# One adaLN transformer block with routed experts: mod rows made once, early loads and masks, two-piece maxima, unrolled loops

## The diff under test

- Set-up makes the four rows `ga`, `sb`, `cb`, `gb` once, with one partition for each batch, and stores them to DRAM at the start of the QKV stage, which loads them into all partitions with five broadcasting DMAs.
- The x, w_qkv and rope loads of the QKV stage, the causal mask, its split halves and the blocks of ones in `k_st` are issued in set-up.
- The stores of the last QKV tile and the loads of group 0 are divided between SyncE and ScalarE.
- The prologue's pieces use the four banks of `ps_s`, two for each of two units in turn, with one VectorE reduction of both pieces.
- In the middle stage ScalarE normalises, the router works on unnormalised exponentials, and VectorE's order is changed. Loops of the middle and shared stages become straight code.

```diff
 setup_stage
+            for u in range(SPB - 1):
+                sp.dma_start(Q["x_in"][:, u, :, :], ...).then_inc(Q["x_loaded"][u], 16)
+            sp.dma_start(Q["wqkv"][:, :, :], ...)   # and cos, sin
+            sp.wait_ge(masks, 2)
+            sp.wait_ge(dve, 4)
+            for half in range(2):
+                for whole, split in ((ident_b, A["ident_2"]), (A["mask_qk"], A["mask_2"])):
+                    for z in range(2):
+                        sp.dma_start(split[z * HROWS:(z + 1) * HROWS, half, :], whole[half * HROWS:(half + 1) * HROWS, :]) \
+                            .then_inc(A["halves_in"], 16)
+        @block.gpsimd
+        def _(pool):
+            pool.memset(A["mask_qk"][:, :], 0.0).then_inc(masks, 1)
...
+            for slot in range(2):
+                for z in range(2):
+                    pool.wait_ge(masks, 2 + 2 * slot + z)
+                    ones = A["k_st"][z * HROWS + 32:(z + 1) * HROWS, slot, 0, :, :]
+                    pool.memset(ones.rearrange("p a t -> p (a t)"), 1.0).then_inc(masks, 1)
...
-            for pair in ((GA, GB), (SB_, CB)):
-                if pair == (SB_, CB):
-                    pe.wait_ge(dve, 8)
-                for b in range(B):
-                    for i, g in enumerate(pair):
-                        for c in range(DC):
-                            last = pe.matmul(ps_g[:, b, i, :], c_rep[:, c * B + b, :], wmod_sb[:, c, g * D:(g + 1) * D],
-                                             start=(c == 0), stop=(c == DC - 1))
-                last.then_inc(products, 1)
+            for half in range(len(MOD_ROWS) // 2):
+                first = MOD_ROWS[2 * half]
+                for c in range(DC):
+                    last = pe.matmul(ps_r[:, 2 * half:2 * half + 2, :].rearrange("b g d -> b (g d)"), c_t[:, c, :],
+                                     wmod_sb[:, c, first * D:(first + 2) * D], start=(c == 0), stop=(c == DC - 1))
+            last.then_inc(products, 1)
 qkv_stage
-            load(0, 0)
-            load(1, 1)
-            load(2, 2)
-            sp.dma_start(wqkv[:, :, :], w_qkv.rearrange("(c p) n -> p c n", p=P)).then_inc(consts, 16)
...
+            sp.dma_start(rows_mod_dram, Q["mod_rows"][:, :, :]).then_inc(mod_io, 16)
+            sp.wait_ge(mod_io, 16)
+            def everywhere(n):
+                return rows_mod_dram[:, MOD_ROWS.index(n), :].unsqueeze(0).to_broadcast([P, B, D])
+            for name, n in (("ga", GA), ("cb", CB), ("sb", SB_)):
+                sp.dma_start(C[name][:, :, :], everywhere(n)).then_inc(mod_io, 16)
+            for half in range(2):
+                sp.dma_start(C["gb"][:, :, :].rearrange("p (b h) d -> p b h d", h=2)[:, :, half, :], everywhere(GB)) \
+                    .then_inc(mod_io, 16)
...
+            act.wait_ge(v_done, NST * TPS + 2)                  # ScalarE, after its last tile
+            store_v(act, B - 1, SPB - 1, (SPB - 1) % 2)
+            act.wait_ge(part3, NST * TPS + TPS)
+            store_qk(act, B - 1, SPB - 1, (SPB - 1) % 2, range(QC // 2, QC))
 attention_stage
-            sp.wait_ge(blank, 2)
-            load_region(0, 0, NQ - 1)
-            sp.wait_ge(init, 1)
-            ... (the eight DMAs of the halves, as now in set-up)
             for slot in range(2):
-                if slot == 1:
-                    sp.wait_ge(pool_own, 4)
-                    load_region(slot, slot, NQ - 1)
-                for r in reversed(range(NQ - 1)):
-                    load_region(slot, slot, r)
+                for r in reversed(range(NQ)):
+                    load_side(sp, slot, slot, r, K_SIDE)
+                    if slot == 1:
+                        load_side(sp, slot, slot, r, Q_SIDE)
                 load_v(slot, slot)
...
+            for r in reversed(range(NQ)):                       # ScalarE
+                load_side(act, 0, 0, r, Q_SIDE)
...
-            for z in range(2):                                  # VectorE
-                ones = k_st[z * HROWS + 32:(z + 1) * HROWS, 0, 0, :, :]
-                v.memset(ones.rearrange("p a t -> p (a t)"), 1.0).then_inc(blank, 1)
+            def early_piece(unit, i):
+                qi, kt, w, _, a, n = unit[0]
+                late = qi >= LATE
+                dst = piece_late[:, a:a + n, :, qi - LATE, kt] if late else piece_rest[:, a:a + n, :, qi, kt]
+                v.wait_ge(early_done, 2 * (i + 1))
+                v.tensor_reduce(dst.rearrange("p n z -> p z n"),
+                                ps_s[:, i % 2, :, 0:n * w].rearrange("p z (n w) -> p z n w", n=n), AX.X, ALU.max) \
+                    .then_inc(early_taken, 1)
...
+            for i, unit in enumerate(UNITS):                    # TensorE
+                if i >= 2:
+                    pe.wait_ge(early_taken, i - 1)
+                pieces([(ps_s[:, i % 2, what.z, :], what) for what in unit], 0, 1, early_done)
 middle_stage
+                    for t in range(TPS):                        # ScalarE
+                        last = act.activation(xn[:, t, :], x1[:, (s + 1) % 2, t, :], ACT.Identity,
+                                              bias=shift[:, t:t + 1], scale=rstd[:, t:t + 1])
+                    last.then_inc(x1_read, 1)
...
+                if has(1):                                      # VectorE's order
+                    shifts(u + 1)
                 if has(0):
                     less_maximum(u)
+                    choose(u)
                 if has(1):
-                    normalise(u + 1, (s + 1) % 2, (s + 1) % RSLOTS, b + (s + 1) // SPB)
-                if has(0):
-                    choose(u)
+                    modulate(u + 1, (s + 1) % RSLOTS, b + (s + 1) // SPB)
-        with engine.Fori(1, B - 1) as b:
+        for b in range(1, B - 1):
 shared_stage
-            with pe.Fori(1, NST // 2) as it:                    # the other four engines likewise
+            for it in range(1, NST // 2):
```

More of the change, by code:

```diff
@@ L131, in block_kernel @@
         )
-        setup_stage(nc, C, ident_dram, cond, wmod, gate_w)
-        qkv_stage(nc, C, x_flat, w_qkv, cos_dram, sin_dram, qk_dram, v_dram)
-        attention_stage(nc, C, qk_dram, v_dram, o_dram)
+        with ExitStack() as front:
+            A = dict(
+                mask_qk=front.enter_context(nc.sbuf_tensor("mask_qk", [P, P], BF16)),
+                ident_2=front.enter_context(nc.sbuf_tensor("ident_2", [P, 2, P], BF16)),
+                mask_2=front.enter_context(nc.sbuf_tensor("mask_2", [P, 2, P], BF16)),
+                k_st=front.enter_context(nc.sbuf_tensor("k_st", [P, 2, HALVES, HG // 2, S], BF16)),
+                halves_in=front.enter_context(nc.semaphore("p0_halves")),
+            )
+            with ExitStack() as first:
+                Q = dict(
+                    cos=first.enter_context(nc.sbuf_tensor("cos", [P, NT, HD], F32)),
+                    sin=first.enter_context(nc.sbuf_tensor("sin", [P, NT, HD], F32)),
+                    wqkv=first.enter_context(nc.sbuf_tensor("wqkv", [P, DC, 3 * D], F32)),
+                    x_in=first.enter_context(nc.sbuf_tensor("x_in", [P, SPB, TPS, D], F32)),
+                    mod_rows=first.enter_context(nc.sbuf_tensor("mod_rows_sb", [B, len(MOD_ROWS), D], F32)),
+                    consts=first.enter_context(nc.semaphore("p0_consts")),
+                    x_loaded=[first.enter_context(nc.semaphore(f"p0_x_loaded{i}")) for i in range(SPB)],
+                )
+                setup_stage(nc, C, Q, A, ident_dram, cond, wmod, gate_w, x_flat, w_qkv, cos_dram, sin_dram)
+                qkv_stage(nc, C, Q, x_flat, rows_mod_dram, qk_dram, v_dram)
+            attention_stage(nc, C, A, qk_dram, v_dram, o_dram)
         middle_stage(nc, C, o_dram, x_flat, w_proj, b_proj, iota_dram, x1_dram, h2_dram, rows_dram,
@@ L327, in qkv_stage @@
         held = sem("p1_held")
-        consts = sem("p1_consts")
-        x_loaded = [sem(f"p1_x_loaded{i}") for i in range(SPB)]
+        mod_io = sem("p1_mod_io")
         const_init = sem("p1_init")
@@ L350, in qkv_stage, with store_v, store_qk @@
         QK_DMAS, V_DMAS = 2 * QC, GPB
+        def store_v(eng, b, s, slot):
+            for hg in range(GPB):
+                row = b * (GPB * S) + (hg * S + s * ST)
+                eng.dma_start(v_dram[ds(row, ST), :].rearrange("(t p) d -> p t d", p=P),
+                              v_out[:, slot, :, hg * HG:(hg + 1) * HG, :].rearrange("p t h w -> p t (h w)")) \
+                    .then_inc(v_stored[slot], 16)
+        def store_qk(eng, b, s, slot, chunks):
+            for c in chunks:
+                side, hc = c // DC, c % DC
+                for half in range(2):
+                    g = b * GPB + (hc * 2 + half)
+                    dst = qk_dram[ds(g, 1), side, :, :, s * ST:(s + 1) * ST]
+                    eng.dma_start(dst.rearrange("o n r t -> r (o n) t"),
+                                  parts[half * 64:half * 64 + 64, slot, :, c, :]) \
+                        .then_inc(qk_stored[slot], 16)
         block = ctx.enter_context(nc.Block())
```

(70 more changed lines are left out.)

167 lines of the change are left out of this document (73 added, 94 removed).

## What the kernel has to compute

```python
mod = (silu(c) @ wmod).reshape(B, 6, 1, -1)
sa, ca, ga, sb, cb, gb = (mod[:, i] for i in range(6))
ga = (2 * (ga >= 0) - 1) * maximum(abs(ga), 0.25)      # gb likewise
h = layernorm(x) * (1 + ca) + sa
x = x + ga * causal_attention(h)                        # 16 heads of 16, rope, w_qkv, w_proj, b_proj
h = layernorm(x) * (1 + cb) + sb
x = x + gb * moe(h)      # softmax router, top 2 of 8 experts (SwiGLU), plus a shared SwiGLU
```

## The kernel as it stood

| what | us |
|---|---|
| median of 3 runs | 3397.8 (3395.02 to 3398.94) |
| profiled execution, its own time | 3396.45 |
| its span | 3394.7 |
| TensorE (PE) busy in the span | 2929.7 (86%) |
| VectorE (DVE) busy | 2576.0 (76%) |
| ScalarE (ACT) busy | 1558.3 (46%) |
| TensorE busy from 0 to 85 us, granted clock 0.82 | 46.36 |
| TensorE busy from 340 to 500 us, granted clock 0.62 | 91.00 |
| VectorE busy from 340 to 500 us | 125.19 |
| TensorE busy from 500 to 2200 us, granted clock 0.98 | 1560.41 |
| TensorE busy from 2270 to 2500 us, granted clock 0.79 | 165.20 |

### One profiled run, no edit

How to read it: one execution, slowest core, us unless ns; L and a number is a source line. 1 busy time by engine, 2 the same in 40 slices (tenths; PEclk the granted TensorE clock), 3 DMA queues, 4 the chain that set the end, 5 groups by cost and what they waited for, 6 DMA issues and landing times. The chain is left out here.

```text
span 3394.7 us, 63091 instructions
## 1 busy us (share of the span) xinstructions
PE 2929.7 (86%) x22564; PEld 1636.2 (48%) x22564; DVE 2576.0 (76%) x4840; ACT 1558.3 (46%) x2096; POOL 882.6 (26%) x1098
## 2 busy tenths in 40 slices
PE   5885479999999999999999996883999999788888
PEld 3553123332333333333333324772888888677776
DVE  3885788899888889888889833765677777566666
ACT  1443046666666666666666672110444444211111
POOL 1775001110111111111111111665233222233333
PEclk8998579999999999999999998775999999899999
DMA  2676311211121211121211104664455445322222
GB/s 69 186 202 175 77 28 50 56 36 46 47 57 47 56 38 44 48 56 47 58 38 44 36 8 116 201 191 161 156 157 161 153 153 158 110 93 93 93 93 74
DMA packets 385872, 315.06 MB, mean 93 GB/s; under 512 B 112636, under 2 KB 372200, under 8 KB 385640
## 3 DMA queue, kind: packets, MB, share of 16 engines
q1 hardware_dynamic: 373352, 278.44, 28.9%
q0 software_dynamic: 12288, 33.57, 3.0%
HBM read 194.27 MB, written 116.92 MB: 92 GB/s over the span
## 5 line engine op out<-in xcount | busy, mean ns | idle before, releaser
L871 ACT ACTIVATE probs<-ps_s 128x1024 f32<-128x1024 f32 (+3 forms) x1280 | 1078.0, 896 | 646.9 <-PE ps_s L1030 646.3
L895 DVE TENSOR_REDUCE piece_rest<-ps_m 128x1 f32<-128x512 f32 (+3 forms) x1344 | 799.8, 646 | 105.2 <-PE ps_m L1005 50.0
L895 DVE TENSOR_REDUCE piece_late<-ps_m 128x1 f32<-128x512 f32 (+2 forms) x960 | 586.5, 666 | 59.8 <-PE ps_m L1005 28.7
L1030 PE MATMUL ps_s<-q_st,k_st 50*128 50x512 bf16 (+7 forms) x5120 | 594.4, 346 | 17.8 <-ACT probs L871 15.2
L1045 PE MATMUL ps_o<-probs,vs 128*32 128x512 f32 (+3 forms) x5120 | 600.6, 541 | 9.2 <-POOL probs L851 7.5
L851 POOL TENSOR_SCALAR_AFFINE_SELECT probs<-probs 128x256 f32<-128x256 f32 x512 | 205.0, 406 | 1522.0 <-ACT probs L871 1516.8
L996 PE MATMUL ps_m<-k_st,q_st 48*128 48x512 bf16 (+3 forms) x2560 | 449.6, 364 | 165.6 <-DVE piece_rest L895 79.2
L996 PEld LDWEIGHTS ps_m<-k_st,q_st 48*128 48x128 bf16 x2560 | 114.6, 93 | 781.6 <-DVE piece_rest L895 386.5
L1030 PEld LDWEIGHTS ps_s<-q_st,k_st 50*128 50x128 bf16 (+1 forms) x5120 | 224.5, 95 | 249.0 <-ACT probs L871 90.8
L1753 ACT ACTIVATE act_g<-ps_g 128x512 f32<-128x512 f32 x117 | 69.9, 597 | 279.2 <-PE ps_u L1845 279.2
L1790 DVE TENSOR_TENSOR hid_f<-act_g,ps_u 128x512 f32<-128x512 f32 x117 | 80.5, 688 | 126.4 <-ACT act_g L1753 126.4
(11 more groups left out here) (226 smaller groups left out, 5016.7 us busy)
## 6 DMA issues: line engine op xcount, KB each, us to landing
qk_parts<-parts SPq DMA_DIRECT2D x128, 192.0 KB, 2.8
k_st<-qk_parts SPq DMA_DIRECT2D x768, 32.0 KB, 1.9
q_st<-qk_parts SPq DMA_DIRECT2D x768, 32.0 KB, 1.9
x_r<-expert_rows SPq DMA_DIRECT2D x39, 512.0 KB, 4.4
expert_made<-made SPq DMA_DIRECT2D x39, 512.0 KB, 2.9
x_in<-in_L_attn_x_dram SPq DMA_DIRECT2D x32, 512.0 KB, 4.5
v_ones<-v_out SPq DMA_DIRECT2D x64, 256.0 KB, 4.7
vs<-v_ones SPq DMA_DIRECT2D x64, 256.0 KB, 3.8
```

The lines of the kernel that those rows point to most:

```text
L871: act.activation(probs[:, u % PSLOTS, 2 * pair:2 * pair + 2, j * P:ST], ps_s[:, pair, :, j * P:ST], ACT.Exp, scale=SCALE).then_inc(exp_don ...
L895: v.tensor_reduce(dst, ps_m[:, bank, 0:n * w].rearrange("p (n w) -> p n w", n=n), AX.X, ALU.max) \
L1030: last = pe.matmul(ps_s[:, pair, z, j * P:ST], k_st[rows, slot, half, pair, kc * P:(kc + 1) * P], q_st[rows, slot, half, pair, qt * ST + j ...
```

## On the chip

New time over old: 0.9747, so faster.

The changed kernel took 3311.6 us (median of 4 runs, 3307.16 to 3317.03) against 3398.37 for the kernel before on the same chip: a ratio of 0.9747, 95% interval 0.9729 to 0.9765, 86.8 us less. The traced execution has a span of 3307.1 us against 3394.7.

The account below looks back on a forecast made before the run. The prediction took the change to act where the kernel is serial (set-up, hand-over, prologue), with TensorE leading the middle stage. Its terms, 28 + 21 + 20 + 9 = 78 us, gave 3320 us, range 3298 to 3345.

Parts of the forecast that it names:

- Set-up: Before QKV: set-up ends near 24 us, QKV's statistics start at once, first norm delayed some 2 us; 28 us saved.
- Hand-over: From QKV to attention: ready ones and masks, two load issuers and divided last stores save 21 us.
- the 18 us for ones, masks and a second issuer: At attention's start: with ones and masks ready and two issuers, first scores come some 18 us sooner.
- The 3 us for the divided last stores: At the end of QKV: dividing the last stores gives 3 us more.
- Prologue: Before attention's first exponential: full units gain 8 us, diagonal units perhaps 9, the 4.09 us load wait goes; 20 us saved.
- Middle stage: Between attention and experts: should hardly move, since TensorE leads and work taken from VectorE is slack; 4 us for loops.
- 4 us for the loop: In the middle stage: straight code instead of loops saves 4 us.
- Shared stage: In the shared stage: 5 us saved.
- The strongest way to the other side: Shared stage stalls on instruction fetch, middle steps 5 us late: 160 us lost, end at 3480; chance of slower 0.04.

## Review

### Why the prediction came out as it did

**Outcome.** The kernel became 86.8 us faster (0.9747); 3320 us was forecast, 3311.6 measured. The main cause is that the serial stretches at the front got shorter: 24.5 us less to the first QKV transposes, 18.6 less from attention's start to its first score, 25.0 less in the prologue of score maxima, 66 us net by the first exponential. A part of each was undone by itself: with the old prologue the stretch from first score to first exponential went from 82.9 back to 104.1 us; with one issuer for the first loads the first exponential came 13.4 us later; with the x and weight loads back in the QKV stage the first transposes came 8.1 us later. What the rows made in four partitions (16.4 us) and the early masks and blocks of ones (13.6) are worth is what these runs leave over; neither was undone alone. That the total lay near the forecast is partly luck: in the pair of traces terms that were too large by 10.6 us (set-up, hand-over, shared stage) stand against terms too small by 21.5 (prologue, attention proper, middle stage).

**Set-up: 28 us forecast, 24.5 measured, right mechanism, wrong size.** The forecast's own terms, statistics at 24 instead of 56.1 us and 2 us lost behind a memset, make 30 and not 28. Set-up was to end near 24 us and ended near 29.5. VectorE's first small operation took 3.41 us instead of 0.28 while GpSimd was filling the blocks of ones, and the row products took 6.16 us. With the x, weight and rope loads back in the QKV stage the first transposes came at 43.9 us instead of 35.8, so early loads carry 8.1 us and 16.4 are left for the rows. GpSimd's memset of the v buffer was to cost 2 us: VectorE's wait ahead of the first norm grew from 1.7 to 3.4. From the first transposes to the last part of q and k the QKV stage itself took 1.1 us longer, with the rows' broadcasts now under it; the cause was not isolated.

**Hand-over: 21 us forecast, 17.8 measured.** Of the two terms the 18 us for ones, masks and a second issuer was right: 18.6, of which 5.0 are the issuer's. The 3 us for the divided last stores were wrong: from the last part made to the next block's start it took 12.5 us against 11.7 before. In the profile after, ScalarE's four v stores took 1.13 us each to issue and its four 192 KB q and k stores 1.78 each, where one queue alone had needed 0.7 to 0.8. While both queues issued they got through 14 stores in 11.7 us, 0.8 us for each, no faster than one queue alone. Loads of 32 KB were issued at 0.46 to 0.48 us each on both queues side by side, as on one alone.

**Prologue: 20 us forecast, 25.0 measured, right mechanism, one term too small.** The terms were 8 us for 48 full units, some 9 for units on the diagonal and 4.1 for a wait for loads, which make 21. A full unit was to go from 1.38 to 1.22 us, the time of one 1024-wide read. One joint reduction does last 1.21 us, but the next starts 1.13 after it, so 48 units give 12.0 us. The wait for the next region's loads is gone, and 8.9 us are left for the diagonal units. With the old buffer and reductions put back 21.2 us were lost; the remaining 3.8 fit the 4.1 us wait.

**Attention proper: nothing forecast, 4.8 us measured.** The change also removed a semaphore increment that GpSimd issued ahead of each of its 512 maskings of a diagonal block, and the forecast passed over it. It lies in the chain from exponential over mask to value product. With it put back alone in attention the stage went from 1594.9 to 1599.6 us, and TensorE's idle time that GpSimd ended went from 1.2 to 7.4 us.

**Middle stage: this step failed.** The forecast said that TensorE leads there, so that work taken from VectorE is slack, and gave 4 us for the loop. It rested on one residual addition, ahead of which VectorE stood idle for 0.99 us. The pair of traces shows 15.7 us, and the new middle stage alone in the kernel before saved 20.8 us (17 to 26). The router's shorter chain alone, two small VectorE operations and three waits fewer in each tile, saved 13.8 us (7 to 17), of which some 2 lie ahead of the stage: VectorE's work was not slack. That TensorE comes last at the addition was right: in the kernel before VectorE was the later one in two of sixteen, by 0.3 and 0.4 us, which cannot make 13.8. What failed is the conclusion, because TensorE's own time in a step did not stay as it was. From the third addition to the sixteenth it was busy 170.0 and 171.5 us in two traces of the kernel before, 165.3 with the router's part and 160.4 after the change, for the same 898 products, at a granted clock of 0.72, 0.72, 0.73 and 0.75; its idle time ahead of the product of the router's logits was 18.1, 23.3, 16.6 and 10.7 us. (The profile models the ends of products, so the split between busy and idle is rough.) How half a microsecond less of VectorE's work in a tile brings this about was not isolated and stays open.

Straight code and ScalarE's normalisation, undone singly, left the stage at 315.9 and 309.0 us from the last exponential to the experts' first transposes, where the same new stage took 307.4 to 319.2 in five kernels; undone together at 320.8. What they are worth stays open, and with it the 4 us for the loop.

**Shared stage: 5 us forecast for straight code, 1.1 measured** in the pair, from its first load to the end (473.2 to 472.1 us). Over all traces the mean is 474.1 us with the loop (four) and 471.6 with straight code (seven), 2.4 less. The strongest way to the other side, stalls in straight code and later middle steps, did not come: in the pair of traces the longest step of the middle stage got shorter, 20.2 to 15.8 us.

### What to carry to other kernels

Serial stretches between stages, where no engine is loaded, pay for most of what is taken from them: here 68 us in three stretches left 66 at the first exponential. Read them as the idle time ahead of the first instruction of a stage and of the first product. Before work on one engine is called slack, look at the idle time ahead of the same instruction in every step, not in one, and at what the leading engine itself waits for. And put a part of a change into the old kernel as well as undo it in the new one: here undoing two parts of the middle stage singly told nothing beside a scatter of 10 us from kernel to kernel, while one part alone in the old kernel, timed beside it on one chip, showed 13.8 us.

### What the runs showed of the hardware

A memset on GpSimd held up some VectorE operations and not others. VectorE's 4x256 scalar addition took 0.28 us in the kernel before and 3.41 after, where GpSimd ran four memsets of 3.56 us each from 1.59 on: it ended at 12.37 us, near the end of the third (12.26). The reciprocal that follows took 1.74 us in both kernels, though the fourth memset was running. The cast of the identity took 0.21 us before and 1.39 after, to 15.91, with the end of the last memset at 15.81. The Trainium skill, page "SBUF — State Buffer", section "SBUF: two separate sides", says that VectorE in a two-port mode and GpSimd take one port pair in turn, for whole instructions. The trace agrees, at 3.1 us for one wait; in which mode these operations ran, no run shows.

In the middle stage the length of a step goes with the granted clock. At 1.00 it is 2.4 GHz and at 0.50 it is 1.2; a step has a part at either, so its mean lies between. Four steps of the kernel after, each with the same 72 or so products (stretch, length, busy time of TensorE, its weight loads, VectorE, ScalarE and GpSimd, granted clock, DMA share, GB/s):

```profile
2086.60:2102.36 15.76, 13.73 (x72) 11.48 (x71) 9.85 (x46) 4.24 (x9) 10.93 (x12) 0.68 0.68 209
2102.36:2116.63 14.27, 12.23 (x72) 10.24 (x71) 9.60 (x46) 4.24 (x9) 8.80 (x11) 0.76 0.72 214
2116.63:2131.07 14.44, 12.09 (x72) 10.30 (x71) 9.66 (x47) 4.35 (x9) 9.40 (x10) 0.76 0.70 214
2131.07:2146.82 15.75, 13.72 (x72) 11.53 (x71) 9.73 (x46) 4.24 (x9) 11.03 (x12) 0.67 0.67 209
```

TensorE's own busy time is 12.1 to 12.2 us in the short steps and 13.7 in the long ones, while VectorE's hardly differs. So a part of the stage's scatter from run to run, and of its gain, goes with the clock: 8.5 us of TensorE's busy time over the stage, at 0.74 after the change against 0.71 before.
